# Sorting 100,000 edges in part by signed products, and a graph-attention loop with its one-hots spread evenly over the window

**Profile.** How to read it: one execution, slowest core, us unless ns; L and a number is a source line. 1 busy time by engine, 2 the same in 40 slices (tenths; PEclk the granted TensorE clock), 3 DMA queues, 4 the chain that set the end, 5 groups by cost and what they waited for, 6 DMA issues and landing times.

```text
span 1882.3 us, 26074 instructions
## 1 busy us (share of the span) xinstructions
PE 1283.7 (68%) x5456; PEld 860.9 (46%) x5457; DVE 1276.0 (68%) x2924; ACT 977.6 (52%) x2313; POOL 812.4 (43%) x858
## 2 busy tenths in 40 slices
PE   0037653467676777777676776776774679999997
PEld 0024432244444544445444454454542246676675
DVE  8998896456777766667777676667778635545545
ACT  7733336356656666666656666666654422222222
POOL 0000006777777777777777777767730000000000
PEclk9997776678878788787788788778778789999999
DMA  5001102333333333333333333333464010000000
GB/s 170 0 17 37 43 34 72 107 106 108 106 107 103 100 102 102 102 99 99 102 102 100 103 100 102 103 97 102 94 51 137 0 51 23 22 11 22 11 22 25
DMA packets 71396, 140.96 MB, mean 75 GB/s; under 512 B 17032, under 2 KB 43974, under 8 KB 71366
## 3 DMA queue, kind: packets, MB, share of 16 engines
q0 software_dynamic: 39936, 110.81, 23.2%
q1 hardware_dynamic: 31430, 29.82, 4.8%
HBM read 127.51 MB, written 13.06 MB: 75 GB/s over the span
## 4 chain that ended last, share of the span: by engine, by line
issue 36%; PE 22%; DVE 19%; ACT 16%; POOL 3%; DVEq 2%; ACTq 1%; DMA 0%; POOLq 0%
PE ps L739 10%; ACT arena_b L520 5%; DVE arena_a L1124 5%; ACT arena_b L513 4%; PE ps L702 4%; PE ps L651 4%; ACT arena_b L515 3%; DVE arena_a L949 3%; PE ps L692 3%; POOL rows_x L426 3%; DVE arena_a L950 3%; ACT arena_b L524 2%; DVE rows_x L1108 2%; DVE arena_a L910 1%; PE ps L659 1%
## 5 line engine op out<-in xcount | busy, mean ns | idle before, releaser
L426 POOL DMA_INDIRECT rows_x<-h_table,idx x832 | 798.2, 959 | 582.8 <-issue 527.8
L739 PE MATMUL ps<-rows_x,arena_b 128*128 128x260 f32 x1664 | 595.0, 499 | 69.7 <-DVE rows_x L1108 50.5
L1124 DVE TENSOR_TENSOR arena_a<-arena_a,ps 128x260 f32 x832 | 350.9, 422 | 290.7 <-PE ps L739 221.9
L739 PEld LDWEIGHTS ps<-rows_x,arena_b 128*128 128x128 f32 x1664 | 368.5, 245 | 157.6 <-issue 63.2
L1108 DVE TENSOR_TENSOR rows_x<-rows_x,ps 128x1024 f32<-128x1024 f32 x208 | 251.4, 1219 | 12.1 <-ACT rows_x L535 0.7
L520 ACT ACTIVATE arena_b<-iota,slot_s 128x128 f32<-128x128 f32 x832 | 253.4, 387 | 11.1 <-PE ps L739 11.1
L513 ACT ACTIVATE arena_b<-ps,minus_n 128x512 bf16<-128x512 f32 x208 | 142.3, 684 | 174.5 <-PE ps L692 174.4
L441 POOL TENSOR_TENSOR r<-ve,half_col 128x4 f32<-128x4 f32 (+1 forms) x13 | 12.7, 977 | 479.4 <-DVE ve L1311 479.4
L702 PE MATMUL ps<-hl_parts,arena_b 128*128 x832 | 115.6, 184 | 133.6 <-ACT arena_b L515 132.8
L619 ACT ACTIVATE arena_a<-ps,b_sb 128x512 f32<-128x512 f32 (+1 forms) x104 | 68.9, 663 | 256.4 <-PE ps L827 256.1
L702 PEld LDWEIGHTS ps<-hl_parts,arena_b 128*128 128x128 bf16 x832 | 82.3, 99 | 243.2 <-issue 226.6
(11 more groups left out here) (249 smaller groups left out, 1335.9 us busy)
## 6 DMA issues: line engine op xcount, KB each, us to landing
rows_x<-h_table,idx POOLq DMA_INDIRECT x832
h_table<-arena_b SPq DMA_DIRECT2D x50, 130.0 KB, 1.9
rows_x<-in_x_dram SPq DMA_DIRECT2D x1, 6144.0 KB
out_dram<-arena_b SPq DMA_DIRECT2D x12, 512.0 KB, 2.8
rows_x<-in_x_dram SPq DMA_DIRECT2D x1, 4096.0 KB, 14.8
rows_x<-in_x_dram SPq DMA_DIRECT2D x1, 2048.0 KB
arena_b<-in_L_ffn_W_dram SPq DMA_DIRECT2D x4, 512.0 KB, 4.7
arena_a<-in_src_dram SPq DMA_DIRECT2D x1, 390.5 KB, 3.1
```

The lines of the kernel that those rows point to most:

```text
L426: pool.indirect_dma_start(out=rows[:, u, t, :], out_offset=None, in_=h_table, in_offset=bass.IndirectOffsetOnAxis(ap=idx[:, u, t:t + 1], a ...
L739: pe.matmul(ps[:, 4 + t % 4, 0:HW], onehot[:, q // 2 % 2, t % BATCH, :], rows[:, u, t, :], start=True, stop=True).then_inc(s_sum, 1)
L1124: dve.tensor_tensor(where, where, ps[:, 4 + t % 4, 0:HW], ALU.add).then_inc(s_add, 1)
```

**Old kernel.**

- Time, median of three: 1886.0 us
- Profiled execution, its own time: 1884.43 us
- Span in the profile: 1882.3 us
- TensorE busy: 1283.7 us (68%)
- VectorE busy: 1276.0 us (68%)
- ScalarE busy: 977.6 us (52%)
- GpSimd busy: 812.4 us (43%)
- Mean granted TensorE clock: 0.837

**Computes.**

```python
z = layernorm(x)
h = (z @ W).reshape(N, 4, 64)
e = leaky_relu((a_l * h).sum(-1)[src] + (a_r * h).sum(-1)[dst], 0.2)
att = softmax of e over the edges that share src      # segment max, exp, segment sum
x = x + segment_sum(att[:, :, None] * h[dst], src).reshape(N, 256)
u = layernorm(x)
w = routing(mean over tokens of u)                    # two experts, their weights
x = x + layernorm(u + sum_k w_k * (gelu(u @ W1_k + b1_k) @ W2_k + b2_k)) * gamma + beta
```

**Patch.** The sort within rows: the left 512 columns are sorted as soon as the edges are packed, ahead of the counts' total and the dummies; columns 832 to 1023 hold a large constant, and the stages skip them where they would change nothing (the right part is 320 columns). All 48 counts are on ScalarE. Ahead of each level q, rows were multiplied by +1 or -1 on VectorE and then transposed; now TensorE multiplies the keys with a diagonal matrix of those signs, made once on GpSimd, in place of the transpose. The first norm's scale is found at level 2 instead of 1; the table runs one block of transposes ahead of its products, and its blocks are dealt out over levels 2 to 7. In the loop ScalarE makes the one-hots of 4 tiles in each of the 8 steps instead of 8 tiles in every second one, behind a wait for the adds of two steps earlier (the semaphore s_add starts at 8, before at 4); the look-up of window k + 2 starts in the second half of window k, so that each step has one spread and one look-up instead of two in steps 0 to 3.

```diff
-    CUTS_ACT = CUTS // 2
+    CUTS_ACT = CUTS
     T = P // H
     BLOCKS = -(-((E + NB * (P - 1)) // P) // T)
     TILES = BLOCKS * T
+    TAIL = TILES & -TILES
+    LOG_TAIL = TAIL.bit_length() - 1
...
+    BEYOND = 1024.0
+    FIRST_ROW = (SN - TILES) * (P // 2) // SN
...
+            pool.wait_ge(s_const, N_CONST)
+            pool.wait_ge(s_cnt, 1)
+            for q in range(LOG_P):
+                pool.tensor_scalar(signs[:, q, :], ident[:, :], turn[:, q + 1:q + 2], None, ALU.mult).then_inc(s_sign, 1)
...
             normalise(0, 0)
+            normalise(1, 1)
             with act.Fori(0, BINS // 2) as i:
                 for u in range(2):
                     b = i * 2 + u
                     act.wait_ge(s_xhp, b + 1)
                     act.activation(xh_t[:, u, :, :].rearrange("p k n -> p (k n)"), ps[:, 4 + u, 0:D], ACT.Copy).then_inc(s_xht, 1)
-                    normalise(b + 1, 1 - u)
+                    normalise(b + 2, u)
...
-            def one_hot(batch, w):
-                for t in range(BATCH):
-                    act.activation(onehot[:, w, t, :], iota_1[:, :], ACT.Abs, scale=-1.0, bias=slot_s[:, ds(batch * BATCH + t, 1)]).then_inc(s_near, 1)
-                for k in range(2):
-                    act.wait_ge(s_near, (batch + 1) * BATCH - (1 - k) * PER)
-                    half = onehot[:, w, k * PER:(k + 1) * PER, :].rearrange("p t n -> p (t n)")
-                    act.activation(half, half, ACT.Relu, scale=-1.0, bias=ones[:, 0:1]).then_inc(s_onehot, 1)
+            def one_hot(step, q):
+                half = onehot[:, q // 2 % 2, q % 2 * PER:(q % 2 + 1) * PER, :]
+                for t in range(PER):
+                    act.activation(half[:, t, :], iota_1[:, :], ACT.Abs, scale=-1.0, bias=slot_s[:, ds(step * PER + t, 1)]).then_inc(s_near, 1)
+                act.wait_ge(s_near, (step + 1) * PER)
+                half = half.rearrange("p t n -> p (t n)")
+                act.activation(half, half, ACT.Relu, scale=-1.0, bias=ones[:, 0:1]).then_inc(s_onehot, 1)
...
-            one_hot(0, 0)
             copy_ids(0, 0)
             for j in range(STEPS):
                 onehots_t(0, j, at_start=True)
             copy_looked_up(0, at_start=True)
+            copy_ids(1, 1)
+            for q in range(2):
+                one_hot(q, q)
+            for j in range(STEPS // 2):
+                onehots_t(1, j)
             weights(0, 0)
-            def window(k, u, gathered):
+            def window(k, u, gathered=None):
                 n = k + 1
                 for q in range(STEPS):
                     if q == 0 and gathered is not None:
                         act.wait_ge(s_gat[u], gathered * 16 * T)
                         place_targets(n + 1, u)
-                    if q == 0:
-                        copy_ids(n, 1 - u)
-                    if q % 2 == 0:
-                        if q or gathered is not None:
-                            act.wait_ge(s_sum, k * T + q * PER)
-                        one_hot(k * (STEPS // 2) + q // 2 + 1, (q // 2 + 1) % 2)
-                    if q < 4:
-                        onehots_t(n, 2 * q)
-                        onehots_t(n, 2 * q + 1)
-                    if q == 4:
+                    if q < STEPS // 2:
+                        onehots_t(n, q + STEPS // 2)
+                    elif q == STEPS // 2:
+                        if gathered is not None:
+                            copy_ids(n + 1, u)
                         copy_looked_up(n)
-                weights(n, 1 - u)
+                    if q >= STEPS // 2 and gathered is not None:
+                        onehots_t(n + 1, q - STEPS // 2)
+                    if q == STEPS - 1:
+                        weights(n, 1 - u)
+                    act.wait_ge(s_add, k * T + (q + 1) * PER)
+                    one_hot(k * STEPS + q + 2, (q + 2) % STEPS)
             with act.Fori(0, BLOCKS // 2 - 1) as i:
                 for u in range(2):
                     window(i * 2 + u, u, i + 1)
-            window(BLOCKS - 2, 0, None)
-            for q in range(0, STEPS - 2, 2):
-                k = BLOCKS - 1
-                act.wait_ge(s_sum, k * T + q * PER)
-                one_hot(k * (STEPS // 2) + q // 2 + 1, (q // 2 + 1) % 2)
-            act.wait_ge(s_add, TILES + 4)
+            window(BLOCKS - 2, 0)
+            for q in range(STEPS - 2):
+                act.wait_ge(s_add, (BLOCKS - 1) * T + (q + 1) * PER)
+                one_hot((BLOCKS - 1) * STEPS + q + 2, q + 2)
...
+            def turn_rows(b, u):
+                pe.wait_ge(s_xh, b + 1)
+                for k in range(KD):
+                    last = pe.transpose(ps[:, 4 + u, k * P:(k + 1) * P], xh[:, u, k * P:(k + 1) * P], ident[:, :])
+                last.then_inc(s_xhp, 1)
             def table_rows(lo, hi):
                 with pe.Fori(lo, hi) as i:
                     for u in range(2):
                         b = i * 2 + u
-                        pe.wait_ge(s_xh, b + 1)
-                        for k in range(KD):
-                            last = pe.transpose(ps[:, 4 + u, k * P:(k + 1) * P], xh[:, u, k * P:(k + 1) * P], ident[:, :])
-                        last.then_inc(s_xhp, 1)
+                        turn_rows(b + 1, 1 - u)
                         pe.wait_ge(s_xht, b + 1)
                         pe.wait_ge(s_hcopy, i * 4)
                         for k in range(KD):
                             last = pe.matmul(ps[:, 6 + u, 0:HW + H], xh_t[:, u, k, :], wx[:, k, :], start=(k == 0), stop=(k == KD - 1))
                         last.then_inc(s_h, 1)
-            def turn_keys(v, n, bank, order):
+            def turn_keys(v, n, bank, order, q=None):
                 for half in order:
                     pe.wait_ge(s_sort, n + 1)
                     for c in range(4):
-                        last = pe.transpose(ps[:, bank + half, c * P:(c + 1) * P], v[:, (half * 4 + c) * P:(half * 4 + c + 1) * P], ident[:, :])
+                        to, block = ps[:, bank + half, c * P:(c + 1) * P], v[:, (half * 4 + c) * P:(half * 4 + c + 1) * P]
+                        if q is None:
+                            last = pe.transpose(to, block, ident[:, :])
+                        else:
+                            last = pe.matmul(to, block, signs[:, q - 1, :], start=True, stop=True)
                     last.then_inc(s_turned, 1)
                     n += 1
                 return n
             n, done = 0, 0
+            pe.wait_ge(s_sign, LOG_P)
             for q in range(1, LOG_P + 1):
-                n = turn_keys(sort_buffer(q, 0), n, 0, (0, 1))
-                if q == 1:
-                    pe.wait_ge(s_wx, 1)
-                elif q >= 4:
-                    table_rows(done, done + 1)
-                    done += 1
+                n = turn_keys(sort_buffer(q, 0), n, 0, (0, 1), q)
+                if q >= 3:
+                    ahead = done + (1 if q < 5 else 2)
+                    table_rows(done, ahead)
+                    done = ahead
                 n = turn_keys(sort_buffer(q, 1), n, 2, (1, 0))
-                ahead = min(done + 3, BINS // 2) if q < LOG_P else BINS // 2
-                table_rows(done, ahead)
-                done = ahead
+                if q >= 2:
+                    if q == 2:
+                        pe.wait_ge(s_wx, 1)
+                        turn_rows(0, 0)
+                    ahead = min(done + 3, BINS // 2) if q < LOG_P else BINS // 2
+                    table_rows(done, ahead)
+                    done = ahead
             turn_keys(sort_buffer(LOG_P + 1, 0), n, 0, (0, 1))
...
-                turn_ids(n)
-                for q in range(4):
+                for q in range(STEPS):
+                    if q == half:
+                        turn_hr(n, 1 - u, gathered)
+                    elif q == half + 1:
+                        turn_ends(n)
+                    elif q == half + 2:
+                        turn_carries(n)
+                    elif q == half + 3:
+                        turn_highest(n)
                     sum_step(k, u, q, (0, PER // 2))
-                    if q:
-                        look_up(n, 2 * q - 1)
-                    spread(n, 1 - u, 2 * q)
+                    if q < half:
+                        look_up(n, half + q - 1)
+                        spread(n, 1 - u, half + q)
+                    elif q == half:
+                        look_up(n, STEPS - 1)
+                        if more:
+                            turn_ids(n + 1)
+                    elif more:
+                        look_up(n + 1, q - half - 1)
+                        spread(n + 1, u, q - half)
                     sum_step(k, u, q, (PER // 2, PER))
-                    look_up(n, 2 * q)
-                    spread(n, 1 - u, 2 * q + 1)
-                turn_hr(n, 1 - u, gathered)
-                sum_step(k, u, 4, (0, PER // 2))
-                look_up(n, 7)
-                sum_step(k, u, 4, (PER // 2, PER))
-                turn_ends(n)
```

(172 more changed lines are left out.)

5 lines of the change are left out of this document (1 added, 4 removed).

**Outcome.** Run time went down by 3.2%.

The changed kernel takes 1825.89 us (median of 4, 1825.32 to 1826.49) against 1887.57 us for the kernel before (median of 4, 1881.87 to 1890.41): a ratio of 0.9677, with a 95% interval of 0.9653 to 0.9701. It is faster by 61.7 us.

What follows compares the result with a forecast made beforehand. The prediction took VectorE to bound the sort and GpSimd nearly to bound the loop. Some 12 us from the front and 44 us from the loop made 56 us less: 1830 us, range 1803 to 1862 us.

Steps and rivals of the forecast that it cites:

- The gathers' own pace is the loop's floor: Loop on GpSimd: a gather takes 1.235 us itself; the rest of 1.316 us is mostly waits for TensorE's sums.
- The size of the loop's gain: Loop: even steps remove half to most of GpSimd's waits, at most 67 us; 44 us taken.
- Uneven steps as the source of GpSimd's waits: Loop: late sums come from ScalarE waiting 35.4 us for spreads and TensorE 26.1 us for transposed one-hots.
- The counts' end on ScalarE: Sort: 24 more counts end about 27 us later, near 62 us; VectorE, through at about 54 us, waits.
- The keys' time before: Sort: keys sorted in rows are ready near 107 us instead of 121 us.
- What follows the row sort: Levels after the row sort: 7 us of saved VectorE sign products mostly given back; split stage 0 costs 0.3 us a level.
- The strongest way to a slower kernel: Loop: new waits lock three engines, 1.36 us a tile, 37 us lost, total near 1911 us; chance of slower 0.05.

**Why the prediction was right, and where a step of it was wrong.**

The forecast was 1830 us, 56 us less than before: 12 us from the sort and 44 us from the loop. Measured were 1825.89 us and 61.7 us. The main cause of the outcome is the loop's order, and in it the spread look-ups: with only the look-ups bunched again in the first four steps of a window the kernel took 1865.3 us, 39.4 us more, and with the whole loop put back 1873.1 us, 47.2 us more. That the total came so close is in part luck: by the two profiles the sort gave 10 us more than forecast and the loop 7 us less.

- **The gathers' own pace is the loop's floor: right, with a small error in its size.** The forecast put a gather at 1.235 us of its own and called the rest of 1.316 us mostly a wait for TensorE's sums. It divided the 43.6 us of issue gaps by all 152 gathers; the profile has 143 such gaps, 0.305 us each, which makes 1.25 us, and that is what a gather takes in mid-loop after the change. GpSimd's waits for sums fell from 55.0 to 14.0 us over the kernel. The proof that the gathers set the pace after the change is the run without VectorE's weighing: 9.75 us less work a window, and the stretch from first to last gather 1051.0 us against 1051.4 us.
- **The size of the loop's gain: near.** The stretch shrank by 38.7 us and the end behind it grew by 1.7 us, so 37.0 us by the two profiles, against 44 us forecast. By the run with the loop put back it is 47.2 us, or 43.9 us when each kernel is compared with the kernel before that was timed beside it. The forecast took its 44 us as a share of a ceiling, with no working for the share.
- **Uneven steps as the source of GpSimd's waits: only in part right.** The forecast blamed two waits, ScalarE's 35.4 us for the spreads and TensorE's 26.1 us for the transposed one-hots, in 200 us. The second fell to 1.7 us; ScalarE's stayed at 35.6 us and did no harm. TensorE's wait for the carries that VectorE makes for the segment maxima, which the forecast did not name, fell as well, from 15.2 to 4.7 us, and both came back with the bunched look-ups (22.2 and 12.5 us). No run separates the two waits. What the bunched look-ups cost is told better by the whole circle of the three engines: it took 42.1 us a window, against the 40.0 us that 32 gathers need. TensorE waited for a gather once between 350 and 1380 us before the change (7.5 us) and 25 times after it (144.8 us). The even one-hots, which the change made as well, bring nothing beside the spread look-ups: with blocks of 8 again the kernel took 1825.9 us.
- **The counts' end on ScalarE: mis-sized.** The forecast added each accumulator read to its count, 24 x 1.12 = 27 us more, an end near 62 us and an idle VectorE from 54 us on. The 24 counts of the kernel before end at 29.4 us, so even 27 us more would give 56 us; and the reads overlap the next count: 48 counts started 0.93 us apart and ended at 52 us, and VectorE waited 2.7 us. The right part and the merge then took 37.4 us up to the first key turn, not 41 us.
- **The keys' time before: misread.** The forecast had the keys sorted in rows near 107 us instead of 121 us. The piece at 121 us is a later one, which stands in the chain; the first key turn before the change is at 115.2 us. So 107 us would have been 8 us ahead of it and not 14 us. Measured were 93.4 us, 21.8 us ahead.
- **What follows the row sort: wrong.** The forecast had the saved sign products mostly given back by longer TensorE products and split stages, and saw no other loss. A signed product is longer: the first turn of 8 blocks took TensorE 3.51 us, and 1.97 us as transposes before. But VectorE did not wait longer for the turns. With 24 of the 48 counts back on VectorE, the levels across rows took 281.2 - 114.9 = 166.3 us against 177.1 us in the kernel before, 10.8 us less, and VectorE's waits for key turns were 7.6 us against 13.9 us. Signed products, split last stages and the table's new order together gave that, and they were not tried one by one. In the changed kernel these 10.8 us vanished in another way: the counts push ScalarE's 50 squares back by 22.5 us, VectorE waits 8.5 us for the last of them and 1.1 us for the root behind it, and the levels take 176.9 us. The forecast had passed over this, though the squares followed the counts on one engine. The two errors nearly cancel in the levels, so the front gained 22.0 us, nearly all of it the earlier first key turn, instead of 12 us.
- **The strongest way to a slower kernel did not come.** The wait of ScalarE for the adds of two steps earlier is 5.7 us in the whole loop. TensorE's wait for ScalarE's one-hots did rise, from 3.2 to 30.9 us, but with the gathers as the pace it costs nothing: with the one-hots in blocks of 8, the time was the same to 0.1 us.

The row sort itself is not faster. With 24 of the 48 counts back on VectorE, the first key turn was at 114.9 us, and at 115.2 us before; skipping dummies makes up just for halving the rows. What the left half's early sort buys is cover for ScalarE's counts: it is what lets all 48 stand on ScalarE at a cost of 2.7 us.

**What to carry to other kernels.**

Where one engine has a fixed pace and others free its buffers, ask first which side waits for the other. Here GpSimd waited for buffers and TensorE all but never for a gather, so the circle of the other engines set the pace, 42.1 us a window against 40.0 us of gathers, although TensorE, the busiest of them, was busy for only 71% of 360 to 1380 us. Spreading the work that has a round trip between two engines shortened that circle. Once the fixed pace is reached, further evening-out brings nothing, and work that has slack can stay where it is. When work is moved to an idle engine, follow what stands behind it in that engine's queue up to its next reader: here about 10 of 21.5 us came back that way.

**What the runs showed that was not expected.**

- A Relu that directly follows the Abs it reads costs ScalarE more than its length: 4 Abs and a Relu, twice, took 3.86 us and 8 Abs with 2 Relu behind them 3.56 us. In the old order of the loop this alone was worth 15.2 us (1888.3 against 1873.1 us); in the new order the shorter form is not needed, as ScalarE has slack.
- The changed kernel's four runs lie within 1.2 us, those of the kernel before within 8.5 us beside them (1881.87 to 1890.41 us). The gathers' pace is not shown to be the reason: without the weighing, also paced by gathers, four runs spread over 6.0 us, and six with the loop's whole order put back, not paced by them, lie within 1.8 us.
- With the same loop the gathers' stretch was 1101.9 us with the new sort and 1090.1 us with the old one. Perhaps 6 us of it come from the profiled execution of the kernel before being a fast one; the rest is not explained.
